# Additions tile by tile, early squares, half of two dense stages transposed by VectorE, and a new VectorE order in the last stage

## The chip, the cores and the metric

The kernel runs on one core of a Trainium2 chip. The time is the device time of one execution in microseconds; less is better. The core has TensorE (PE, matmuls; its weight loads are shown as PEld), VectorE (DVE), ScalarE (ACT), GpSimd (POOL, which here issues indirect DMAs) and SyncE (SP, which here issues all other DMAs). Each engine runs its own queue in order, and they wait for each other by semaphores.

## The reference

x has 50000 nodes of 128 features, there are 12500 edges sorted by destination, all in float32. Three layers of a graph network, then a second, single one, each with a residual and a layer norm:

```python
for l in range(3):
    msg = relu(h[src] + edge_attr)
    agg = segment_sum(msg, dst, n)
    z = (1.0 + eps[l]) * h + agg
    u = z @ W1[l] + b1[l]                       # 128 -> 256
    u = relu(gamma[l] * (u - u.mean(0)) * rsqrt(u.var(0) + 1e-5) + beta[l])
    h = relu(u @ W2[l] + b2[l])                 # 256 -> 128
    h_list.append(h)
x = layernorm(x + concatenate(h_list, 1) @ lin_w + lin_b)
h = x @ W.T
x = layernorm(x + h + segment_sum(h[src], dst, n))
```

## The kernel before

**Tiling.** Nodes go in 98 groups of 512 (four rows of 128 features in each of 128 partitions, 256 KB). Edges go in 98 tiles of 128, and tiles in chunks of 2, 5, twelve times 7, 4, 2 and 1 (`SIZES`). The code counts layers l = 0, 1, 2; the text says layers 1 to 3.

**Edge stage of a layer.** The batch norm's mean and variance of u are worked out from the sums z^T z and z, so that they are known before u is. For each group TensorE adds the squares h^T h (`gram_sums`, L971). For each tile: GpSimd gathers h[src] (`gather_src`, L493) into a ring of three chunk buffers, VectorE adds it to the edge attributes, a whole chunk at a time (`add_edge_attr`, L696), ScalarE takes the relu, a whole chunk at a time (`relu_msg`, L1180), TensorE sums the edges of each destination by a matmul with a comparison matrix (`sum_tile`, L1016). A destination can go on in the next tile: VectorE adds the first row of the sum into the next tile's first row (`inject`, L709), so that tiles form a chain from TensorE to VectorE and back. ScalarE copies the sum (`copy_total`, L1190), VectorE adds it to the gathered z rows (`add_total`, L718 in layer 1, L720 later) and makes the operand of a second matmul (`make_mix`, L725; `cross_tile`, L1021). In layer 1 the same loop also transposes x, multiplies it by the first part of lin_w, scales it and stores it (L681, L687, L987, L996). Then GpSimd puts the changed rows back into z in DRAM (`put_rows`, L531); SyncE loads a group of z only when the puts that concern it are done. In layers 2 and 3 SyncE starts to load h for the squares after all stores of h and z of the dense stage before; the loop of TensorE squares one group in each step and starts the tiles six steps later (`LEAD`).

**Dense stage of a layer.** Per group n: SyncE loads z (`load_z`), TensorE transposes it (`transpose_z`, L1040), ScalarE copies it out (`copy_zT`, L1196), TensorE multiplies by W1 (`up`, L1051), ScalarE applies scale, bias and relu (L1207), TensorE multiplies by W2 (`down`, L1057), ScalarE takes the relu (L1225), and TensorE transposes h back to rows (`rows_of_h`, L1065), which VectorE copies to `row` and, scaled, to `z_new` (`copy_h`, L778, L780). SyncE stores h by columns, h by rows and the new z. In each step TensorE's order is up(i), transpose_z(i + 1), rows_of_h(i - 2), down(i - 1). There are six buffers of z and two of zT. After its puts GpSimd gathers the rows of the new z for the next layer (`gather_dst`, L523), as far as they are stored.

In layer 3 z is transposed in another way: SyncE loads a group by four DMAs in which each run is 32 elements, so that a block transpose of 32x32 by VectorE (`transpose_blocks`, L793), issued four groups ahead, gives the whole transpose. TensorE there has `linear` (L1076) in the place of the transposes of h, and VectorE normalizes.

**Last stage.** A round (`final_steps`) treats one group and two tiles a and b: VectorE takes the reciprocal of the standard deviation of group g - 2 (`o_rstd`, L896), does tile work, takes statistics (L884, L891) of group g - 1; ScalarE normalizes (L1281) and takes the square roots (L1235). From a certain round on there are no tiles left (`alone`), and VectorE normalizes a quarter of the group (`normalize_part`, L903). At the end GpSimd puts the rows of the edges into the output (L571).

## Time and profile before

| | us |
|---|---|
| runs | 2493.62, 2490.56, 2496.9 (median 2493.62) |
| profiled execution | 2494.0, its span 2492.0 |
| PE busy | 2266.2 (91%) |
| PEld busy | 1644.0 (66%) |
| DVE busy | 1274.1 (51%) |
| ACT busy | 1218.0 (49%) |
| POOL busy | 1227.8 (49%) |

The shares are of the span and mix stages with different limits. The stages, from the span's start: edges 1 from 0 to 346 us, dense 1 to 780, edges 2 to 955, dense 2 to 1385, edges 3 to 1580, dense 3 to 2172, then the last stage. In a row of the timeline the first number is the start, the second the time from the first start to the last end of the merged instructions, xN their count; the brackets hold the engine's idle time ahead of it and who ended it. A float32 matmul shows as two instructions. "issue" is time in which the engine waited for nothing that the profile shows.

### The profile page before, as it was taken

To read this page: it belongs to the slowest core of one execution; us is meant where nothing else is said; L and a number is where in the kernel's file an instruction comes from. 1 tells how busy PE (TensorE), PEld (TensorE's weight loads), DVE (VectorE), ACT (ScalarE), POOL (GpSimd) and SP (SyncE) were. 2 spreads that over 40 slices of the span, in tenths; PEclk is the share of its full clock that TensorE was granted. 3 is DMA by queue.
4 is the path that set the end of the run, shared out by engine and by line. 5 is a ranking of instruction groups with operands and counts; after the bars stand their busy time and mean duration, and the time that the engine had idled before them with its cause. 6 is when DMAs were issued, how large, how long until landed. Compare 5 with 4: busy or idle time off the path is not lost.

```text
span 2492.0 us, 45577 instructions
## 1 busy us (share of the span) xinstructions
PE 2266.2 (91%) x12779; PEld 1644.0 (66%) x12779; DVE 1274.1 (51%) x4547; ACT 1218.0 (49%) x2782; POOL 1227.8 (49%) x1195
## 2 busy tenths in 40 slices
PE   6989979999997998999999699899999999977774
PEld 5989955555555995555555598566666666667763
DVE  4776633333332553333333356466666666668875
ACT  2333336666663334666666233333333334368884
POOL 6777657424313777724322577751123221177672
PEclk9999989999998998999999899899999999999998
DMA  7999948878777885877777787788889888666584
GB/s 238 294 324 315 339 157 279 273 261 277 261 259 237 262 258 179 283 265 268 272 255 247 244 265 217 192 245 225 223 230 242 227 230 232 202 199 196 179 273 156
DMA packets 556801, 609.33 MB, mean 245 GB/s; under 512 B 259851, under 2 KB 300014, under 8 KB 556554
## 3 DMA queue, kind: packets, MB, share of 16 engines
q1 hardware_dynamic: 518922, 534.31, 67.5%
q0 software_dynamic: 37632, 72.11, 10.0%
q8 instruction: 107, 1.75, 0.3%
q14 instruction: 140, 1.15, 0.1%
HBM read 328.73 MB, written 282.50 MB: 245 GB/s over the span
## 4 chain that ended last, share of the span: by engine, by line
PE 72%; DVE 7%; POOL 6%; issue 6%; ACT 4%; DMA 2%; SPq 0%; POOLq 0%; DVEq 0%; ACTq 0%
PE ps L1051 20%; PE ps L1057 20%; PE ps L1076 10%; PE ps L971 6%; PE ps L1040 3%; PE ps L1065 3%; POOL hd L523 2%; POOL got L493 2%; PE ps L1016 2%; PE ps L996 2%; PE ps L1021 1%; PE ps L1142 1%; DVE ea L696 1%; DVE ystat L884 1%; ACT ea L1180 1%
## 5 line engine op out<-in xcount | busy, mean ns | idle before, releaser
L523 POOL DMA_INDIRECT hd<-z_rows,dst_i x294 | 293.6, 998 | 900.8 <-DMA z_rows<-z_new 815.8
L1051 PE MATMUL ps<-zT,w 128*128 128x512 f32 x1176 | 559.0, 598 | 7.9 <-DVE zT L793 4.9
L1057 PE MATMUL ps<-vT,w 128*128 128x512 f32 x1176 | 553.3, 593 | 0.0
L1207 ACT ACTIVATE vT<-ps,bn_bias,bn_scale 128x512 f32<-128x512 f32 x588 | 448.7, 774 | 49.7 <-PE ps L1051 16.7
L778 DVE COPY row<-ps 128x512 f32<-128x512 f32 x196 | 135.5, 692 | 605.7 <-PE ps L1065 599.5
L1051 PEld LDWEIGHTS ps<-zT,w 128*128 128x128 f32 x1176 | 225.0, 192 | 291.1 <-issue 279.2
L531 POOL DMA_INDIRECT z_rows<-hd,put_i x294 | 289.0, 983 | 116.9 <-issue 83.8
L971 PE MATMUL ps<-xg 128*128 128x128 f32 (+1 forms) x2352 | 321.4, 282 | 20.8 <-DMA xg<-h_rows 20.8
L971 PEld LDWEIGHTS ps<-xg 128*128 128x128 f32 (+1 forms) x2352 | 297.0, 199 | 21.7 <-DMA xg<-h_rows 21.7
L1057 PEld LDWEIGHTS ps<-vT,w 128*128 128x128 f32 x1176 | 200.7, 191 | 141.1 <-issue 141.1
L1225 ACT ACTIVATE hT<-ps,b_c 128x512 f32<-128x512 f32 x194 | 133.3, 687 | 261.0 <-PE ps L1057 261.0
L493 POOL DMA_INDIRECT got<-h_rows,src_i x196 | 226.8, 1157 | 59.8 <-issue 59.1
L709 DVE SCALAR_TENSOR_TENSOR ea<-ps,cont,ea 1x128 f32<-1x128 f32 x336 | 113.6, 338 | 213.0 <-PE ps L1016 167.9
L1223 ACT ACTIVATE hT<-ps,b_c 128x512 f32<-128x512 f32 x98 | 67.3, 687 | 308.1 <-PE ps L1057 308.1
L824 DVE TENSOR_SCALAR z_new<-row,ystd,ynm 128x128 f32<-128x128 f32 x392 | 109.5, 348 | 199.8 <-DMA z_rows<-z_new 199.8
L1190 ACT ACTIVATE tot<-ps,rep_c 128x128 f32<-128x128 f32 x294 | 107.5, 366 | 180.2 <-DVE ea L709 167.0
L1040 PEld LDWEIGHTS ps<-ident,z 128*128 128x128 f32 x784 | 98.8, 142 | 116.9 <-issue 103.2
L1016 PE MATMUL ps<-ea,eq 128*128 128x128 f32 x678 | 137.1, 284 | 32.5 <-DVE ea L709 30.9
L1076 PEld LDWEIGHTS ps<-lin,got 128*128 128x128 f32 x784 | 126.2, 191 | 52.9 <-issue 49.6
L1076 PE MATMUL ps<-lin,got 128*128 128x128 f32 x784 | 151.7, 275 | 4.6 <-DMA xg<-y_rows 1.7
L1076 PE MATMUL ps<-lin,ea 128*128 128x128 f32 x784 | 151.6, 275 | 0.0
L1076 PE MATMUL ps<-lin,hT 128*128 128x128 f32 x784 | 151.6, 275 | 0.0
(171 smaller groups left out, 3787.1 us busy)
## 6 DMA issues: line engine op xcount, KB each, us to landing
z_rows<-z_new SPq DMA_DIRECT2D x344, 256.0 KB, 4.2
z<-z_rows SPq DMA_DIRECT2D x294, 256.0 KB
h_cols<-hT SPq DMA_DIRECT2D x196, 256.0 KB, 2.5
h_rows<-row SPq DMA_DIRECT2D x196, 256.0 KB, 2.7
xg<-h_rows SPq DMA_DIRECT2D x196, 256.0 KB
got<-h_cols SPq DMA_DIRECT2D x98, 256.0 KB
ea<-h_cols SPq DMA_DIRECT2D x98, 256.0 KB
xg<-y_rows SPq DMA_DIRECT2D x98, 256.0 KB
```

The costliest lines, as they stand in the source:

```text
L493: pool.indirect_dma_start(got[k][:, u, :], None, rows, bass.IndirectOffsetOnAxis(src_i[:, t:t + 1], 0), bounds_check=rows.shape[0] - 1, oo ...
L523: pool.indirect_dma_start(hd[:, t, :], None, rows, bass.IndirectOffsetOnAxis(dst_i[:, t:t + 1], 0), bounds_check=rows.shape[0] - 1, oob_is ...
L531: pool.indirect_dma_start(Z_flat, bass.IndirectOffsetOnAxis(put_i[:, t:t + 1], 0), hd[:, t, :], None, bounds_check=NODES - 1, oob_is_err=F ...
L778: dve.tensor_copy(row[k][:, :, :], psR[:, :].rearrange("p (r d) -> p r d", d=D)).then_inc(row_up, 1)
L971: last = pe.matmul(psG[:, 0:D], rows, rows, start=first, stop=final)
L1016: pe.matmul(total[:, 0:D], eq[:, t, :], rows[:, t - STARTS[c], :], start=True, stop=True).then_inc(tile_sum, 1)
L1040: last = pe.transpose(psZ[:, r * P:(r + 1) * P], z[q][:, r * D:(r + 1) * D], ident[:, :])
L1051: pe.matmul((psU0, psU1)[c][:, :], w1[:, c * D:(c + 1) * D], zT[n % 2][:, :], start=True, stop=True).then_inc(u_up, 1)
L1057: last = pe.matmul(psH[:, :], w2[:, c, :], vT[n % 2][:, c, :], start=c == 0, stop=c == 1)
L1076: last = pe.matmul(psL[g % 2][:, r * D:(r + 1) * D], cols[:, r * P:(r + 1) * P], lin[:, y, :], start=y == 1, stop=y == LAYERS)
L1207: act.activation(vT[n % 2][:, c, :], (psU0, psU1)[c][:, :], ACT.Relu, bias=bn_bias[:, c:c + 1], scale=bn_scale[:, c:c + 1]).then_inc(v_up, 1)
L1225: act.activation(hT[n % 2][:, :], psH[:, :], ACT.Relu, bias=b2_c[:, :], accum_out=h_sums[:, g:g + 1]).then_inc(hT_up, 1)
```

## The change

- `add_edge_attr` and `relu_msg` work on one tile instead of one chunk, three to five tiles ahead of the tile that is summed (`added`); who waits for a chunk's messages now waits for a tile's.
- In layers 2 and 3 TensorE squares 14 groups (`EARLY`) before the first tile and spreads the other 84 over the 98 tiles (`squared`); SyncE loads the first six groups of h and the first three chunks of edge attributes of the next layer in the second half of the dense stage before it, and no longer waits for all stores there.
- In layers 1 and 2 every odd group of the dense stage is loaded and transposed as in layer 3 (`by_blocks`); even groups stay with TensorE and ScalarE.
- In the last stage VectorE does tile a first, then `o_rstd`; in rounds without tiles, `o_rstd` and `normalize_part` stand behind the statistics of the next group.

Cut to its core:

```diff
+EARLY = 14
+def by_blocks(n):
+    return n >= GROUPS * (LAYERS - 1) or n % 2 == 1
+def blocks_through(n):
+    return sum(by_blocks(m) for m in range(n + 1))
+def plain_through(n):
+    return n + 1 - blocks_through(n)
+def z_landed(n):
+    return sum(64 if by_blocks(m) else 16 for m in range(n % ZS, n + 1, ZS))
+def squared(t):
+    return EARLY + max(t, 0) * (GROUPS - EARLY) // TILES
+def added(t):
+    return min(max(t + 3 + (t >= 8) + (t >= 12), 0), TILES)
@@ SyncE, load_z
-                if l == LAYERS - 1:
-                    if g >= ZS:
-                        sp.wait_ge(block_T, g - ZS + 1)
-                    else:
-                        sp.wait_ge(z_T, n - ZS + 1)
+                if n >= ZS:
+                    sp.wait_ge(z_T, plain_through(n - ZS))
+                    sp.wait_ge(block_T, blocks_through(n - ZS))
+                if by_blocks(n):
                     for b in range(4):
@@ SyncE, edge stage
-                if l:
-                    for k in range(2):
-                        sp.wait_ge(row_stored[k], 16 * PAIRS * l)
-                        sp.wait_ge(z_stored[k], 16 * PAIRS * l)
+                else:
+                    for g in range(XS, EARLY + XS - 1):
+                        load_h(l, g)
+                        if g == XS + 4:
+                            load_weights(l)
+                    for t in range(TILES):
+                        if t and t == STARTS[CHUNK_OF[t]] and CHUNK_OF[t] + RING - 1 < NSC:
+                            load_ea(l, CHUNK_OF[t] + RING - 1)
+                        for g in range(squared(t) + XS - 1, min(squared(t + 1) + XS - 1, GROUPS)):
+                            load_h(l, g)
@@ SyncE, dense stages 1 and 2
+                        j = i - GROUPS // 2
+                        if 0 <= j < XS:
+                            load_h(l + 1, j)
+                        elif XS <= j < XS + RING:
+                            load_ea(l + 1, j - XS)
@@ VectorE
-            def add_edge_attr(l, c):
+            def add_edge_attr(l, t):
...
-                dve.wait_ge(src_in[k], 16 * slot_tiles(n))
-                dve.wait_ge(ea_in[k], 16 * slot_chunks(n))
-                dve.tensor_tensor(ea[k][:, rows, :], ea[k][:, rows, :], got[k][:, rows, :], ALU.add).then_inc(msg_add, 1)
+                if u == 0:
+                    dve.wait_ge(src_in[k], 16 * slot_tiles(n))
+                    dve.wait_ge(ea_in[k], 16 * slot_chunks(n))
+                dve.tensor_tensor(ea[k][:, u, :], ea[k][:, u, :], got[k][:, u, :], ALU.add).then_inc(msg_add, 1)
...
-                    if -2 <= t < TILES - 2 and t + 2 == STARTS[CHUNK_OF[t + 2]]:
-                        add_edge_attr(l, CHUNK_OF[t + 2])
+                    for ahead in range(added(t - 1), added(t)):
+                        add_edge_attr(l, ahead)
...
                 if l < LAYERS - 1:
+                    for g in range(4):
+                        if by_blocks(l * GROUPS + g):
+                            transpose_blocks(l * GROUPS + g)
                     for g in range(GROUPS):
+                        if g + 4 < GROUPS and by_blocks(l * GROUPS + g + 4):
+                            transpose_blocks(l * GROUPS + g + 4)
                         copy_h(l, g)
@@ VectorE, last stage
-                if g >= 2:
+                tile_step(a)
+                if 2 <= g and not alone(g - 2):
                     o_rstd(g - 2)
-                tile_step(a)
-                if g >= 2 and alone(g - 2):
-                    normalize_part(g - 2)
                 if 1 <= g <= GROUPS:
                     o_stats(g - 1)
                 tile_step(b)
                 if 1 <= g <= GROUPS:
                     o_aggregate(g - 1)
+                if 2 <= g and alone(g - 2):
+                    o_rstd(g - 2)
+                    normalize_part(g - 2)
@@ TensorE, edge stages 2 and 3
+                    for g in range(EARLY):
+                        gram_sums(l, g)
+                    for t in range(TILES + 3):
+                        if t < TILES:
+                            sum_tile(l, t)
+                            for g in range(squared(t), squared(t + 1)):
+                                gram_sums(l, g)
+                        if t >= 3:
+                            cross_tile(l, t - 3)
@@ TensorE, dense stages
-                    if l < LAYERS - 1 and i + 1 < GROUPS:
+                    if i + 1 < GROUPS and not by_blocks(n + i + 1):
                         transpose_z(n + i + 1)
```

## Rows read from the trace of the kernel before

**Rows 1.** Busy time by stage: columns in the first line; x counts instructions.

```profile
core 0: us, PE busy (x) PEld busy (x) DVE busy (x) ACT busy (x) POOL busy (x), PEclk, DMA share, GB/s
0.00:346.00 346.00, 293.01 (x2467) 287.08 (x2467) 222.52 (x613) 109.78 (x315) 238.30 (x229) 0.95 0.84 284
346.00:780.00 434.00, 425.38 (x1568) 230.66 (x1568) 131.53 (x195) 275.59 (x491) 175.46 (x179) 0.99 0.76 259
780.00:955.00 175.00, 147.65 (x1187) 142.07 (x1187) 90.62 (x326) 50.13 (x116) 135.22 (x120) 0.93 0.79 238
2172.00:2492.00 320.00, 224.20 (x1673) 199.34 (x1671) 230.87 (x1350) 226.55 (x863) 199.15 (x201) 0.94 0.63 200
```

**Rows 2.** Timeline, TensorE, one group of the first dense stage: start us, us, work.

```profile
602.50 1.88 PE L1051 MATMUL ps<-zT,w 128*128 128x512 f32 x4
604.22 0.60 PE L1040 MATMUL ps<-ident,z 128*128 128x128 f32 x4
604.66 0.60 PE L1065 MATMUL ps<-ident,hT 128*128 128x128 f32 x4
605.10 1.88 PE L1057 MATMUL ps<-vT,w 128*128 128x512 f32 x4
606.81 1.88 PE L1051 MATMUL ps<-zT,w 128*128 128x512 f32 x4
```

**Rows 3.** Groups by form, last dense stage: the 32x32 block transposes.

```profile
L793 DVE STREAM_TRANSPOSE zT<-z 128x512 f32<-128x512 f32 x93 | 101.3, 1089 | 0.8 <-PE ps L1051 0.8
```

**Rows 4.** SyncE's DMA queue, 100 us of plain traffic, then 16 us of block loads.

```profile
q1 hardware_dynamic: 13354, 24.31, 69.3%
...
q1 hardware_dynamic: 9907, 1.23, 49.2%
```

**Rows 5.** Timeline, SyncE's queue, third dense stage: issue of one block load.

```profile
1703.45 2.58 SPq L352 DMA_DIRECT2D z<-z_rows  x4
```

**Rows 6.** Timeline, second edge stage: one addition of seven tiles, one of one.

```profile
864.03 2.04 POOL L493 DMA_INDIRECT got<-h_rows,src_i  x1 [0.30 <-issue]
864.12 1.07 DVE L696 TENSOR_TENSOR ea<-ea,got 128x896 f32<-128x896 f32 x1
866.27 0.34 DVE L709 SCALAR_TENSOR_TENSOR ea<-ps,cont,ea 1x128 f32<-1x128 f32 x1 [1.09 <-ACT ea L1180]
...
945.07 0.27 DVE L696 TENSOR_TENSOR ea<-ea,got 128x128 f32<-128x128 f32 x1
```

**Rows 7.** Timeline, second edge stage: first gather, first put, first dense matmul.

```profile
789.54 1.00 POOL L493 DMA_INDIRECT got<-h_rows,src_i  x1 [0.30 <-issue]
...
933.13 1.06 POOL L531 DMA_INDIRECT z_rows<-hd,put_i  x1 [0.30 <-DVE hd L720]
...
957.69 3.78 PE L1051 MATMUL ps<-zT,w 128*128 128x512 f32 x4 [0.68 <-ACT zT L1196]
```

**Rows 8.** Timeline, VectorE, first edge stage: three injections.

```profile
162.05 0.34 DVE L709 SCALAR_TENSOR_TENSOR ea<-ps,cont,ea 1x128 f32<-1x128 f32 x1 [0.90 <-PE ps L1016]
164.75 0.34 DVE L709 SCALAR_TENSOR_TENSOR ea<-ps,cont,ea 1x128 f32<-1x128 f32 x1 [0.90 <-PE ps L1016]
168.63 0.34 DVE L709 SCALAR_TENSOR_TENSOR ea<-ps,cont,ea 1x128 f32<-1x128 f32 x1 [1.09 <-ACT ea L1180]
```

**Rows 9.** Busy time by stage, 20 us of the first edge stage; columns as rows 1.

```profile
130.00:150.00 20.00, 19.02 (x170) 18.86 (x169) 13.51 (x37) 7.53 (x22) 15.72 (x15) 1.00 1.02 351
```

**Rows 10.** Timeline, VectorE, last stage: with tiles, then without.

```profile
2283.27 0.18 DVE L896 RECIPROCAL ystd<-ystd 128x4 f32<-128x4 f32 x1 [0.36 <-ACT ystd L1235]
2285.50 0.34 DVE L709 SCALAR_TENSOR_TENSOR got<-ps,cont,got 1x128 f32<-1x128 f32 x1 [0.24 <-PE ps L1016]
2286.95 0.18 DVE L896 RECIPROCAL ystd<-ystd 128x4 f32<-128x4 f32 x1 [0.36 <-ACT ystd L1235]
...
2421.68 0.18 DVE L896 RECIPROCAL ystd<-ystd 128x4 f32<-128x4 f32 x1 [0.36 <-ACT ystd L1235]
2423.82 0.18 DVE L896 RECIPROCAL ystd<-ystd 128x4 f32<-128x4 f32 x1 [0.36 <-ACT ystd L1235]
```

More of the change, by code:

```diff
@@ L488, in gather_src @@
                 if n >= RING:
-                    pool.wait_ge(msg_add, n - RING + 1)
+                    pool.wait_ge(msg_add, tiles_through(n - RING))
                 rows = H_flat[l]
@@ L768, in batch_norm, with transpose_blocks @@
                 return done[0]
+            def transpose_blocks(n):
+                dve.wait_ge(z_in[n % ZS], z_landed(n))
+                dve.wait_ge(u_up, 2 * max(n - 1, 0))
+                dve.transpose(zT[n % 2][:, :].rearrange("p (l c h) -> p h l c", l=4, c=32), z[n % ZS][:, :]).then_inc(block_T, 1)
             def copy_h(l, g):
@@ L781, in copy_h @@
                                   ALU.mult).then_inc(z_new_up, 1)
-            def transpose_blocks(g):
-                n = (LAYERS - 1) * GROUPS + g
-                q = n % ZS
-                before = 16 * len(range(q, n - g, ZS))
-                dve.wait_ge(z_in[q], before + 64 * len(range(q, n + 1, ZS)) - 4 * before)
-                if g >= 2:
-                    dve.wait_ge(u_up, 2 * (n - 1))
-                else:
-                    dve.wait_ge(u_up, 2 * (n - g))
-                dve.transpose(zT[n % 2][:, :].rearrange("p (l c h) -> p h l c", l=4, c=32), z[q][:, :]).then_inc(block_T, 1)
             def y_rstd(g):
@@ L1080, in _ @@
             for l in range(LAYERS):
-                for s in range(TILES + LEAD + 3):
-                    t = s - LEAD
-                    if 0 <= t < TILES:
-                        sum_tile(l, t)
-                    if l == 0 and s < FOURS:
-                        spread_ids(s)
-                    if l == 0 and s < GROUPS:
-                        transpose_x(s)
-                    if s < GROUPS:
-                        gram_sums(l, s)
-                    if l == 0 and 1 <= s < GROUPS + 1:
-                        linear_x(s - 1)
-                    if 0 <= t - 3 < TILES:
-                        cross_tile(l, t - 3)
+                if l == 0:
+                    for s in range(TILES + LEAD + 3):
+                        t = s - LEAD
+                        if 0 <= t < TILES:
+                            sum_tile(l, t)
+                        if s < FOURS:
+                            spread_ids(s)
+                        if s < GROUPS:
+                            transpose_x(s)
+                            gram_sums(l, s)
+                        if 1 <= s < GROUPS + 1:
+                            linear_x(s - 1)
+                        if 0 <= t - 3 < TILES:
+                            cross_tile(l, t - 3)
+                else:
+                    for g in range(EARLY):
+                        gram_sums(l, g)
+                    for t in range(TILES + 3):
+                        if t < TILES:
+                            sum_tile(l, t)
+                            for g in range(squared(t), squared(t + 1)):
+                                gram_sums(l, g)
+                        if t >= 3:
+                            cross_tile(l, t - 3)
                 batch_norm(l)
                 n = l * GROUPS
-                if l < LAYERS - 1:
+                if not by_blocks(n):
                     transpose_z(n)
@@ L1174, in copy_xT, with relu_msg @@
                     act.activation(to[:, :, 0:TAIL_P], of[:, :, 0:TAIL_P], ACT.Copy, accum_out=h_sums[:, g:g + 1]).then_inc(xT_up, 1)
-            def relu_msg(l, c):
-                n = l * NSC + c
-                k = n % RING
-                act.wait_ge(msg_add, n + 1)
-                act.activation(ea[k][:, 0:SIZES[c], :], ea[k][:, 0:SIZES[c], :], ACT.Relu).then_inc(msg_up, 1)
+            def relu_msg(l, t):
+                c = CHUNK_OF[t]
+                row = ea[(l * NSC + c) % RING][:, t - STARTS[c], :]
+                act.wait_ge(msg_add, l * TILES + t + 1)
+                act.activation(row, row, ACT.Relu).then_inc(msg_up, 1)
             def copy_total(l, t):
@@ L1243, in _ @@
                         copy_total(l, t)
-                    if -2 <= t < TILES - 2 and t + 2 == STARTS[CHUNK_OF[t + 2]]:
-                        relu_msg(l, CHUNK_OF[t + 2])
+                    for ahead in range(added(t - 1), added(t)):
+                        relu_msg(l, ahead)
                 act.wait_ge(bn_var_up, l + 1)
@@ L1248, in _ @@
                 n = l * GROUPS
-                if l < LAYERS - 1:
+                if not by_blocks(n):
                     copy_zT(n)
@@ L1256, in _ @@
                         relu_u(n + i)
-                    if l < LAYERS - 1 and i + 1 < GROUPS:
+                    if i + 1 < GROUPS and not by_blocks(n + i + 1):
                         copy_zT(n + i + 1)
```

61 lines of the change are left out of this document (30 added, 31 removed).

## The prediction

> **What bounds the kernel now.** I read the page first (span and slices), then the busy time by stage, then one period of each stage in the timeline, then who waits for whom, then the DMA queues. I count stages by layer: edges 1, dense 1, edges 2, dense 2, edges 3, dense 3, and the last stage. Stages that repeat a pattern stand once in the rows.
>
> In dense 1 TensorE is busy 425 of 434 us at full clock, while VectorE is busy 132 and ScalarE 276 [rows 1]. Its period is 606.81 - 602.50 = 4.31 us for a group: 1.72 of `up`, 0.44 of z's four transposes, 0.44 of h's four, 1.71 of `down` [rows 2]. Dense 2 is the same. So TensorE sets the pace, and only a matmul removed makes these stages shorter.
>
> In the edge stages no engine is full all the time [rows 1]. An addition of seven tiles takes 1.07 us; behind it `relu_msg` and then the injection of the next tile wait, 1.09 us of it in the row; an addition of one tile takes 0.27 [rows 6]. GpSimd issues one gather in 1.00 + 0.30 us [rows 7], but the gather that starts beside the seven-tile addition takes 2.04 [rows 6]. From the first gather to the first put there are 933.13 - 789.54 = 143.6 us, or 1.47 for each of 98 gathers; 24.6 us later the first dense matmul runs, behind 14 to 15 puts, their landing and the load of z [rows 7]. So the end of edges 2 and 3 hangs on GpSimd's queue. In edges 1 TensorE holds the pace: a step is 164.75 - 162.05 = 2.70 us, and the step at a new chunk 168.63 - 164.75 = 3.88 [rows 8].
>
> In the last stage VectorE is busiest, but only 231 of 320 us [rows 1]. A round of one group and two tiles takes 2286.95 - 2283.27 = 3.68 us, and in it VectorE waits 0.36 for ScalarE's square root and 0.24 for TensorE; without tiles a round takes 2.14, again with the 0.36 in it [rows 10].
>
> **The change part by part.** The profiled execution took 2494.0 us (span 2492.0), the median of the runs is 2493.62: the sum is made against 2494.0 and needs no correction.
>
> *Dense 1 and 2.* Of 98 groups 49 are transposed by VectorE. TensorE loses four transposes in each: 2 x 49 x 0.44 = 43.1 us [rows 2]. A pair of groups then takes 2 x 4.31 - 0.44 = 8.18 us. ScalarE loses a copy. VectorE gets one transpose of 1.09 us in a pair [rows 3] on top of 2 x 1.34 (131.5 / 98) [rows 1], so 3.8 of 8.18. In VectorE's order the transpose stands ahead of `copy_h` and waits for `up(g+2)`, behind which h's rows come only 0.44 us later: `copy_h` is about 0.65 us later than before, and TensorE asks for its end a step later. That is covered. SyncE's queue issues four DMAs in 2.58 us instead of one [rows 5]; behind them queue the stores of hT, h and z, but the load falls into the time in which SyncE waits for `relu_h` anyway. The bytes are the same, the packets are not: plain traffic takes 0.693 x 1600 / 13354 = 83 ns a packet, mostly 2 KB; block loads 0.492 x 256 / 9907 = 12.7 ns a packet of 128 bytes [rows 4]. So a plain load costs 128 x 83 / 16 = 0.66 us of all sixteen DMA engines, a block load 2048 x 12.7 / 16 = 1.63. DMA is busy 0.76 x 434 = 330 us in dense 1 [rows 1]; with 49 x 0.97 = 48 more it would be 378 of 412 us, 0.92. Tight, but six buffers of z lie between load and use. I take 42 us, 1 off for the starts. Bounds: 43 above; 21 below, if every second microsecond won is lost to late transfers.
>
> The Trainium skill (DMA: Bandwidth & Descriptors, Specifications) wants transfers of 512 bytes or more for line rate. The row agrees in direction, 128 bytes in 12.7 ns against 2 KB in 83. By that rule dense 1 and 2 would become DMA-bound; by the row they stay just below.
>
> *Edges 1.* Each later chunk costs 3.88 - 2.70 = 1.18 us of stall [rows 8]. With additions and relus three to five tiles ahead, one at a time, the stall goes: VectorE has 13.5 of 20 us busy [rows 9], and 0.27 more in a step leaves it below 2.70. Twelve chunks lie ahead of the last store of z, which releases the puts: 14 us. DMA is at a share of 1.02 and 351 GB/s here [rows 9], and the shorter chunk (7 x 2.70 = 18.9 us for 20.1) asks for 351 x 20.1 / 18.9 = 373, so I take 13. Bounds 4 and 15.
>
> *Edges 2 and 3.* GpSimd's long gathers go: twelve times 1.04 us, 143.6 - 12.5 = 131 us to the first put. The floor is 98 x 1.30 = 127.4, a gain of 16.2 for each of two layers. The cost on the other side is bounded by the rival below, 10 us lost for each. I take 11.5 twice, 23. Squares: the first 14 groups are squared ahead of the first tile, where TensorE waits for the first gather anyway; the work is moved, not removed, and since GpSimd's queue ends the stage I price it at 0. If GpSimd were faster than the tiles, it would be worth the nine squares that move, 9 x 0.88 = 8 us (a square is taken as twice the four transposes of [rows 2]). Early loads of h and edge_attr (nine transfers on SyncE's queue in the second half of dense 1 and 2, ahead of nothing but stores) cost 9 x 0.66 = 6 us of DMA time spread over nine groups, priced at 0 and in the bound of the dense stages. The ring condition on `msg_add` still asks for the last tile of a chunk, now added earlier. At the end of the stage the last five tiles follow the last addition, some 5 us, but the puts take 24.6 and cover them and the batch norm.
>
> *Last stage.* `o_rstd` moves behind `tile_step(a)`, so the square root has some three operations of about 0.27 us beside it: the wait of 0.36 goes, and the first addition of the round no longer stands behind the reciprocal, some 0.1 more. The 0.24 behind TensorE's tile sum stays. A round becomes 3.2. Over 49 full rounds that is 49 x 0.45 = 22; eight rounds with part of the tile work give 2; 34 rounds without tiles lose part of their 0.36, but ScalarE's normalization now waits for the part that VectorE does behind statistics, I take 0.12 each, 4. Sum 28. ScalarE is busy 227 of 320 us [rows 1], 0.71, or 2.6 of a round, so it comes next. Bounds 12 (ScalarE in the way after 0.2 us) and 36.
>
> Sum: 42 + 13 + 23 + 28 = 106 us; 2494 - 106 = **2388**.
>
> **Rivals.**
>
> *A. The port.* GpSimd's gather and VectorE's two-input operations keep each other out. For it: 2.04 us beside the 1.07 [rows 6]. Against it: the wait seems to come from the gather's start falling between two back-to-back VectorE operations. If each addition of 0.27 blocks a gather, seven cost 1.89 instead of 1.04: twelve chunks lose 10 us in each of two layers instead of gaining 11.5. 2388 + 43 = **2431**.
>
> The Trainium skill (SBUF — State Buffer, SBUF: two separate sides) says that the shared pair of ports is locked for a whole instruction, for VectorE operations with two SBUF inputs only against GpSimd ones that read SBUF, and that the other side blocks fully. By this rule A would hold; of the rows, the 2.04 agrees.
>
> *B. DMA-bound dense stages.* The 43 us are half lost: 2388 + 21 = **2409**.
>
> *C. ScalarE in the last stage.* Only 12 of 28 come: 2388 + 16 = **2404**.
>
> *D. Slower than before.* Place: SyncE's queue in dense 1 and 2. Mechanism: the 2.58 us issue [rows 5] of each block load stands wholly in the path of the store of h, and `copy_h` waits for it. A pair then takes 8.18 + 2.58 = 10.8 us: 98 x (10.8 - 8.62) = 214 us added, the other parts give 64: **2644**. It decides from 8.62 + 64 / 98 = 9.3 us a pair. Against it: the load's issue falls into SyncE's wait for `relu_h`, and no row of dense 3, where every group is loaded so, shows TensorE held up.
>
> *E. The change does not do what it says*, because in each stage the wait removed is replaced by another just as long: **2490**.
>
> **How the numbers follow.** Forecast 0.60, A 0.13, B 0.10, C 0.09, D 0.04, E 0.04. The range takes in all bounds above, 2494 - 119 = 2375, less 3 for squares that help, and reaches to A: 2372 to 2431. Outside lie D, E and pairs of rivals, under 0.2. Within 0.3% (7.5 us) is about what a measurement can tell from no change. Faster 0.92, same 0.04, slower 0.04.
>
> **What would show it.** Right: TensorE's period in dense 1 alternates 4.31 and 3.87 with L1051 without idle; no gather of 2.04 us, first put some 12 us sooner after the first gather; edges 1 without steps of 3.88; L896 without its 0.36 wait and rounds of 3.2. Wrong: TensorE idle behind `zT`, `row` or z in dense 1; gathers above 1.3 us in most tiles; ScalarE as the releaser of TensorE in the last stage. Most fragile is DMA at 0.92.

## The result: 1.4% faster, and why that is a third of what was forecast

| | before | after |
|---|---|---|
| runs beside each other, median | 2494.82 | 2459.68 |
| ratio | | 0.9864, 95% interval 0.9834 to 0.9893 |
| profiled execution, its span | 2494.0, 2492.0 | 2462.9, 2461.1 |
| edges 1 | 352.4 | 344.3 |
| dense 1 | 418.1 | 423.0 |
| edges 2 | 187.1 | 183.1 |
| dense 2 | 418.7 | 426.3 |
| edges 3 | 188.5 | 182.2 |
| dense 3 | 592.4 | 593.9 |
| last stage | 325.3 | 298.8 |

Times in us. Here a dense stage is counted from the start of its first `up` to the start of its last, and an edge stage is what lies between (both read from TensorE's timeline), so the borders lie some us beside the round ones of [rows 1]. The last stage here runs from the start of the last `up` of dense 3 to the end of GpSimd's last put; some 9.5 us more pass until the span ends, before and after. The change won 8.1 + 4.0 + 6.3 us in the edge stages and 26.5 in the last, and lost 4.9 + 7.6 in the two dense stages that it was to shorten by 21 each, and 1.5 in dense 3. The forecast was 2388, and its range ended at 2372 and 2431; the result lies outside. Three quarters of the miss of 72 us are one term: dense 1 and 2 were priced at -42 us and came at +12.5. Most of the rest is in edges 2 and 3.

In the changed kernel the lines to look for are L824 and L826 (`copy_h`), L1080 (`transpose_z`), L1091 (`up`), L1097 (`down`), L1105 (`rows_of_h`), L814 (block transposes), L380 and L383 (block load, which is the load of a group by four DMAs in runs of 128 bytes, and plain load of z), L388, L393 and L360 (stores of hT, h and z). Busy time by stage after; columns as [rows 1]:

```profile
core 0: us, PE busy (x) PEld busy (x) DVE busy (x) ACT busy (x) POOL busy (x), PEclk, DMA share, GB/s
0.00:344.00 344.00, 291.62 (x2471) 286.79 (x2471) 227.56 (x694) 125.95 (x397) 235.07 (x234) 0.95 0.84 288
344.00:767.00 423.00, 405.06 (x1344) 204.91 (x1345) 185.23 (x239) 247.28 (x434) 169.05 (x172) 0.99 0.89 266
767.00:950.00 183.00, 153.29 (x1217) 142.38 (x1215) 99.20 (x414) 70.16 (x206) 130.58 (x123) 0.95 0.75 227
2152.00:2461.00 309.00, 231.87 (x1753) 206.83 (x1751) 233.39 (x1391) 220.58 (x871) 201.36 (x203) 0.94 0.68 216
```

In dense 1 TensorE is no longer full: it is idle for 18 of 423 us, and 23 of 426 in dense 2. Who holds it up is in the groups of instructions between 450 and 700 us (columns: line, engine, work, count, busy us, mean ns, then the idle time ahead and its releasers), first before, then after:

```profile
L778 DVE COPY row<-ps 128x512 f32<-128x512 f32 x58 | 40.1, 692 | 171.6 <-PE ps L1065 171.6
```

```profile
L824 DVE COPY row<-ps 128x512 f32<-128x512 f32 x56 | 38.7, 692 | 122.3 <-DMA h_rows<-row 122.3
L1105 PE MATMUL ps<-ident,hT 128*128 128x128 f32 x224 | 34.5, 277 | 13.3 <-DVE z_new L826 13.0
```

Before, `copy_h` waited for TensorE alone. Now it waits for the store of h two groups back, which must leave the buffer `row`, and TensorE's next transposes of h wait for `copy_h`. One of the worst places, in TensorE's timeline:

```profile
578.46 1.88 PE L1091 MATMUL ps<-zT,w 128*128 128x512 f32 x4
583.36 0.72 PE L1105 MATMUL ps<-ident,hT 128*128 128x128 f32 x4 [3.02 <-DVE z_new L826]
583.87 3.53 PE L1097 MATMUL ps<-vT,w 128*128 128x512 f32 x4
587.24 1.88 PE L1091 MATMUL ps<-zT,w 128*128 128x512 f32 x4
```

The wait of 3.02 us costs twice: the `down` behind it takes 3.53 us for 1.88, at a granted clock of 0.53 (from 583.87 to 587.40 us). SyncE's queue in a calmer place, one pair of groups:

```profile
489.17 0.33 SPq L383 DMA_DIRECT2D z<-z_rows  x1
489.54 0.43 SPq L388 DMA_DIRECT2D h_cols<-hT  x1
490.02 0.43 SPq L393 DMA_DIRECT2D h_rows<-row  x1
490.49 0.50 SPq L360 DMA_DIRECT2D z_rows<-z_new  x1
491.11 2.82 SPq L380 DMA_DIRECT2D z<-z_rows  x4
493.98 0.62 SPq L388 DMA_DIRECT2D h_cols<-hT  x1
494.63 1.06 SPq L393 DMA_DIRECT2D h_rows<-row  x1
495.74 0.43 SPq L360 DMA_DIRECT2D z_rows<-z_new  x1
497.88 0.32 SPq L383 DMA_DIRECT2D z<-z_rows  x1
```

From one plain load to the next it needs 497.88 - 489.17 = 8.71 us, more than the 8.18 that TensorE needs for the pair. No row stands behind a wait for another engine. The one gap, 497.88 - 496.17 = 1.71 us, stands ahead of the load of every even group (some 1.9 us each time), and there the code reads two registers (`put_need`) for its next waits. So SyncE is full, and it runs a whole step behind: the 98 copies `row` and the 98 stores of h in the two timelines, taken in pairs, give 2.2 us from the end of a copy to the issue of its store before (median), and 4.5 us after. The next copy into that buffer, which waits for the store to land, starts 3.4 us after the store's issue. This lateness of h's store is used below as the measure; it was read in the same way in every run, and the values are those of dense 1.

### The profile page after: what moved, and what is told of

Read it like the earlier page. It is cut to its first block, busy times and chain, and to the rows that moved or that the text cites. A ratio compares the mean times of both kernels' runs of the same rounds, so it can differ in the third digit from the quotient of the medians.

```text
span 2461.1 us, 45760 instructions
## 1 busy us (share of the span) xinstructions
PE 2229.1 (91%) x12387; PEld 1592.5 (65%) x12387; DVE 1398.5 (57%) x4888; ACT 1207.4 (49%) x2927; POOL 1205.0 (49%) x1195
## 4 chain that ended last, share of the span: by engine, by line
PE 54%; DMA 11%; issue 9%; POOL 9%; DVE 8%; SPq 7%; ACT 2%; POOLq 1%; ACTq 0%; DVEq 0%
PE ps L1097 15%; PE ps L1091 14%; PE ps L1116 11%; POOL got L531 6%; DMA z_rows<-z_new 4%; DMA h_rows<-row 4%; PE ps L1011 3%; SPq L380 3%; PE ps L1036 2%; PE ps L1105 2%; DVE ystat L923 2%; POOL hd L561 2%; PE ps L1056 2%; DMA got<-h_rows,src_i 1%; DVE z_new L826 1%
## 5 line engine op out<-in xcount | busy, mean ns | idle before, releaser
L1091 PE MATMUL ps<-zT,w 128*128 128x512 f32 x1176 | 559.7, 599 | 10.5 <-DVE zT L814 9.1
L1097 PE MATMUL ps<-vT,w 128*128 128x512 f32 x1176 | 557.9, 597 | 0.0
L1091 PEld LDWEIGHTS ps<-zT,w 128*128 128x128 f32 x1176 | 226.0, 193 | 297.5 <-issue 282.0
L824 DVE COPY row<-ps 128x512 f32<-128x512 f32 x196 | 135.4, 691 | 405.7 <-DMA h_rows<-row 377.4
L1097 PEld LDWEIGHTS ps<-vT,w 128*128 128x128 f32 x1176 | 202.1, 192 | 142.5 <-issue 142.5
L814 DVE STREAM_TRANSPOSE zT<-z 128x512 f32<-128x512 f32 x196 | 216.8, 1106 | 92.8 <-PE ps L1091 56.7
L531 POOL DMA_INDIRECT got<-h_rows,src_i x196 | 213.7, 1090 | 62.5 <-issue 56.4
L1230 ACT ACTIVATE ea<-ea 128x128 f32<-128x128 f32 x294 | 90.1, 309 | 185.2 <-DVE ea L736 184.9
L1105 PEld LDWEIGHTS ps<-ident,hT 128*128 128x128 f32 x784 | 90.1, 141 | 113.2 <-issue 105.5
L826 DVE TENSOR_SCALAR z_new<-ps,self_w 128x512 f32<-128x512 f32 x196 | 146.1, 746 | 28.3 <-DMA z_rows<-z_new 26.3
L1105 PE MATMUL ps<-ident,hT 128*128 128x128 f32 x784 | 119.9, 276 | 43.7 <-DVE z_new L826 39.8
```

The lines of the kernel that those rows point to most:

```text
L531: pool.indirect_dma_start(got[k][:, u, :], None, rows, bass.IndirectOffsetOnAxis(src_i[:, t:t + 1], 0), bounds_check=rows.shape[0] - 1, oo ...
L814: dve.transpose(zT[n % 2][:, :].rearrange("p (l c h) -> p h l c", l=4, c=32), z[n % ZS][:, :]).then_inc(block_T, 1)
L826: dve.tensor_scalar(z_new[k][:, :, :], psR[:, :].rearrange("p (r d) -> p r d", d=D), self_w[:, l + 1:l + 2], None, ALU.mult).then_inc(z_ne ...
L1091: pe.matmul((psU0, psU1)[c][:, :], w1[:, c * D:(c + 1) * D], zT[n % 2][:, :], start=True, stop=True).then_inc(u_up, 1)
L1097: last = pe.matmul(psH[:, :], w2[:, c, :], vT[n % 2][:, c, :], start=c == 0, stop=c == 1)
L1105: last = pe.transpose(psR[:, r * D:(r + 1) * D], hT[n % 2][:, r * P:(r + 1) * P], ident[:, :])
```

## The experiments

All ratios are against the kernel before on the same chip, with 95% intervals. Where did the dense gain go? First the parts alone and left out.

**Without blocks in dense 1 and 2.**

```diff
-    return n >= GROUPS * (LAYERS - 1) or n % 2 == 1
+    return n >= GROUPS * (LAYERS - 1)
```

> The changed kernel, but dense 1 and 2 transpose every group with TensorE and ScalarE as before; all other parts stay. The changed kernel's dense stages took 423.0 and 426.3 us from the first to the last `up`, those of before 418.1 and 418.7. Theory 1 (the block loads cost more than the 43 us of transposes that they save, through late stores of h): both fall back to about 418 to 420 and the whole is at 2462.9 - 5 - 7 = 2451 us, faster than the changed kernel. Theory 2 (the early loads of the next layer's h and edge attributes hurt the dense stages): they are here too, so the dense stages stay above 420 and the stalls of TensorE behind `z_new` stay; whole 2460 or above. Theory 3 (blocks are worth their 21 us a stage, something else took it): 2462.9 + 43 = 2500.

Measured 2454.00, ratio 0.9824 (0.9808 to 0.9841): the blocks, added last, cost some 10 us. Dense 1 and 2 took 418.3 and 418.5, as before, and with the early loads in them TensorE never waited for `z_new`.

**Blocks alone** (`by_blocks` and its waits put into the kernel before, nothing else).

> The kernel of before with nothing but the transposition by blocks of every odd group in dense 1 and 2; no early loads, additions by chunk, old last stage. Theory 1 (block loads alone cause the late stores): dense 1 and 2 at 420 to 426 us as in the changed kernel, whole 2494 + 0 to 13 = 2494 to 2507. Theory 2 (it takes the early loads as well): dense 1 and 2 near 97 x 4.09 = 397 to 405 us, whole 2454 to 2470. My prediction had 2452 for this kernel.

Measured 2491.87, 0.9977 (0.9968 to 0.9987): 5.7 us won instead of 42. Dense 415.0 and 418.7; TensorE waits 11.2 and 15.3 us for `z_new`. The blocks lose their gain by themselves, and the early loads take 10 to 16 us more.

**Long rows.** Four DMAs for each odd group as in the change, but of 2048-byte rows.

```diff
+if n < GROUPS * (LAYERS - 1):
+    sp.dma_start(z[q][32 * b:32 * (b + 1), :], Z[ORDER[g]][32 * b:32 * (b + 1), :]).then_inc(z_in[q], 16)
```

> The changed kernel, but the four DMAs of a block load in dense 1 and 2 bring whole rows of 2048 bytes (32 partitions each) instead of runs of 128 bytes; VectorE's transposes are the same instructions, on wrongly laid out data, so what is computed from those groups is not the reference. It takes away the 2048 small packets and keeps the four issues. Theory 1a (the small packets' time, on the DMA engines or on the way to them, is what makes stores late): DMA share falls from 0.89 to about 0.76, TensorE no longer waits for `z_new`, each dense stage takes about 400 us, whole 2462.9 - 23 - 26 = 2414. Theory 1b (four issues instead of one are enough to hold SyncE's queue): a load's four issues still take 2.5 us or more, gain under 10 us.

Measured 2414.98, 0.9669 (0.9646 to 0.9692); dense 400.9 and 399.6. It fitted my theory of the DMA engines' time to the microsecond. But it changed two things: four issues took 2.01 us of SyncE in the row below (2.11 in the median of dense 1) instead of 2.6 to 4.4 (median 2.79), and h's store was 2.2 us late, as before.

```profile
606.75 2.01 SPq L381 DMA_DIRECT2D z<-z_rows  x4
```

**The four DMAs of a block load spread** between the stores.

```diff
 store_hT(l, i - 2)
+load_block(*rest, 1)
 store_h(l, i - 3)
+load_block(*rest, 2)
 store_z(l + 1, i - 3)
+load_block(*rest, 3)
```

> The changed kernel, but in dense 1 and 2 the four DMAs of a block load are no longer issued in one go: one stands where the load stood, one behind the store of hT, one behind the store of h, one behind the store of z. Same packets, same bytes. Theory 1c (stores are late because SyncE's queue stands 2.6 to 4.4 us in one piece in front of them): each waits at most a quarter of that, TensorE's 18 and 23 us behind `z_new` mostly go, whole 2462.9 - 30 = 2433. Theory 1a (DMA engines are short of time, whatever the order): dense stages stay at 418 to 426 us, whole within 8 us of 2463.

Measured 2460.26, 0.9858 (0.9841 to 0.9874), dense 416.3 and 425.8, lateness 3.9 us: dense 1 is 6.7 us shorter, but the whole takes as long as the changed kernel (2459.68). The order does not give back what was lost.

**ScalarE issues the store of hT.**

```diff
-sp.dma_start(HT[l + 1][g], hT[k][:, :]).then_inc(hT_stored[k], 16)
+act.dma_start(HT[l + 1][g], hT[k][:, :]).then_inc(hT_stored[k], 16)   # behind relu_h
```

> The changed kernel, but in dense 1 and 2 the store of hT is issued by ScalarE, which makes hT, on its own queue, right behind `relu_h`. SyncE issues one DMA less for each group and the store of h has one less transfer ahead of it in its own queue; bytes and packets are the same. Theory 1a (time of the DMA engines, spent on 128-byte packets): little changes in the dense stages, 415 to 426 us, whole 2450 to 2466. Theory 1d (place in one queue: the store of h lands late because it stands behind hT and the blocks in one row): TensorE's waits for `z_new` go, dense stages near 405, whole 2430. ScalarE pays about 0.4 us a group for the issue out of its idle time, nothing by either theory.

Measured 2422.03, 0.9705 (0.9679 to 0.9730); dense 405.1 and 403.4, lateness 1.3. Same bytes, same packets, and the DMA share between 450 and 700 us rose from 0.90 to 0.94 while TensorE got nearly full. The theory that the DMA engines' time is the bound fell here. I took the separate row of transfers for the cause.

**No early loads.**

```diff
-if 0 <= j < XS:
-    load_h(l + 1, j)
-elif XS <= j < XS + RING:
-    load_ea(l + 1, j - XS)
```

> The changed kernel, but the first six groups of h and three chunks of edge attributes of the next layer are loaded at the start of the edge stage, not in the second half of the dense stage. The squares before the first tile stay. Theory 1a: the nine early loads cost 6 us of DMA time in a stage that has none to spare, so each of dense 1 and 2 gains 6 to 8 us (to 415 and 418, as in the kernel with blocks alone), and edges 2 and 3 lose at most the landing of the first loads, 2 to 4 us each. Whole 2462.9 - 14 + 6 = 2455. Rival (early loads cost nothing, because they only use time between transfers): dense stages unchanged and edges 2 and 3 longer, whole 2463 to 2470.

Measured 2449.56, 0.9822 (0.9805 to 0.9838); dense 416.3 and 418.4: 6.7 and 7.9 us less, as expected, for nine DMAs fewer.

**Long rows and one more load.**

```diff
+sp.dma_start(got[m % RING][:, 0:6, :], x[768 * (g // 2):768 * (g // 2) + 768, :]) # reshaped
```

> Block loads in rows of 2048 bytes as in the run with long rows (wrong layout, so what is computed is not the reference), and with each of them one further load of 384 KB in rows of 3072 bytes into a buffer that is free then. It costs the sixteen DMA engines about 128 x 126 ns / 16 = 1.0 us for each pair of groups, as much as the small packets cost over long ones (1.63 - 0.66 = 0.97), but with no small packet. Theory 1a (what counts is the time taken from the DMA engines): dense stages go back from 400 to 415 to 425 us, whole 2415 + 30 to 50 = 2445 to 2465. Rival (small packets hurt by themselves, by their number or the way they are issued): dense stages stay near 400 to 405, whole 2415 to 2425.

Measured 2492.15, 0.9985 (0.9973 to 0.9997), dense 436.1 and 441.4, lateness 3.5. All of the gain went, and more. But the run adds an issue to SyncE as well as DMA time (share 0.95), so it does not tell the two apart.

**h and z ahead of hT**, in one queue.

```diff
+store_h(l, i - 3); store_z(l + 1, i - 3)
 store_hT(l, i - 2)
-store_h(l, i - 3); store_z(l + 1, i - 3)
```

> The changed kernel, but in dense 1 and 2 SyncE issues in each step first the stores of h and z, then that of hT (before: hT, h, z). One queue as in the changed kernel, same DMAs. Theory 1e (it is what stands ahead of h in the row that counts): h's store goes out a transfer earlier, TensorE waits less for `z_new`, dense stages at 405 to 412 us, whole about 2435. Theory 1d (a separate queue is what counts; in one row the order changes nothing, because each transfer still has a whole period's transfers ahead of it): dense stages at 418 to 426 us, whole 2455 to 2465.

Measured 2459.48, 0.9865 (0.9845 to 0.9885); dense 419.4 and 425.9. The same loss, but with another victim:

```profile
L1105 PE MATMUL ps<-ident,hT 128*128 128x128 f32 x224 | 35.6, 282 | 11.9 <-ACT hT L1275 11.6
```

TensorE now waits for hT, whose buffer is not free: ScalarE waits 29.7 us for the stores of hT between 450 and 700 us. Whoever stands last in SyncE's step is late.

**A small load in the place of hT's store**, which ScalarE issues.

```diff
+sp.dma_start(small[k][:, :], x[P * (m % GROUPS):P * (m % GROUPS) + P, 0:16])
```

> The changed kernel with ScalarE issuing the store of hT, as in the run that took 2422.03, and in the place where SyncE issued that store it now issues a load of 64 bytes for each of 128 partitions into a small buffer that nobody reads: one issue of about 0.4 us, 8 KB instead of 256 KB. It gives SyncE its issue time back and keeps the transfers of hT out of its row. Theory 1d (the row of transfers counts): dense 1 and 2 stay at 403 to 408 us, whole 2418 to 2430. Theory 1f (only SyncE's time to issue counts, since all queues share the same sixteen DMA engines): the dense stages go back to 415 to 426 us, whole 2445 to 2465.

Measured 2477.48, 0.9932 (0.9916 to 0.9949); dense 429.0 and 436.2, lateness 4.2 again. hT's 256 KB are still in the other queue, and 8 KB in SyncE's undo it all. To issue them took SyncE 57.3 us in dense 1, the stores of hT in the changed kernel 56.2. In SyncE's timeline, at the place of the pair shown above, where the stores of hT took 0.43 and 0.62:

```profile
489.41 0.43 SPq L390 DMA_DIRECT2D small<-in_x  x1
493.84 0.62 SPq L390 DMA_DIRECT2D small<-in_x  x1
```

Nor do the small load's packets of 64 bytes fill the DMA engines: they took 4.9 of 250 us between 450 and 700, at a DMA share of 0.90 as in the changed kernel. So what counts is not bytes, but one more issue in this queue. The time fell outside what either theory gave: it lost 17 us more than the changed kernel. In the profiled executions dense 1 and 2 together are 16 us longer than in the changed kernel, and SyncE's issues of block loads there take 13 us more (147.1 + 149.0 for 140.5 + 142.8). With ScalarE's store alone they took 147.2 + 148.2 too; why they are longer is not settled. The Trainium skill (DMA: Bandwidth & Descriptors, Rules for kernel authors) says that spreading DMAs over the issuing engines gives no bandwidth and saves only sequencer issue time. These runs agree, and here this time is what decides.

**No register reads from group 36 on.** All DMAs stay.

```diff
+if g == 36:
+    for k in range(2):
+        sp.wait_ge(put_done[k], 8 * CT * CHUNKS * (l + 1))
-if g % 2 == 0:
+if g % 2 == 0 and g < 36:
     for k in range(2):
         need = sp.value_load(put_need[0:1, k, g // 2:g // 2 + 1], ...)
```

> The changed kernel, but from group 36 of each dense stage on, SyncE no longer reads two registers ahead of each even load of z to learn how many puts it must wait for: it waits once for all puts of the layer, which are done by then (last put at 444.5 us, group 36 is loaded at about 474). All DMAs, their order and their queue stay. Theory S (SyncE's own time is full: 0.74 issue and 0.23 in those reads): a pair of groups needs 1.9 us less of SyncE, so in the last two thirds of dense 1 and 2 TensorE's waits for `z_new` end; two thirds of the 26 and 30 us lost there come back, dense stages at 401 to 409 us, whole 2462.9 - 36 = 2427, range 2418 to 2436. Theory 1a or 1d (DMA engines, or the row of transfers): nothing changes, 2455 to 2466.

Measured 2435.30, 0.9763 (0.9740 to 0.9785); dense 409.3 and 408.5, lateness 2.7. No transfer was touched, and 24 us came back: neither the DMA engines nor the number of transfers in the row explains that, SyncE's time does. The gap ahead of the load of an even group fell from about 1.9 us to 0.1. The longest row in the waits of SyncE's queue between 450 and 700 us shows the room (columns: waited for, us, times, longest), before, after the change, then in this run:

```profile
SPq L362 <- ACT hT L1225: 85.2, 53, 2.5
```

```profile
SPq L388 <- ACT hT L1275: 5.0, 13, 0.7
```

```profile
SPq L392 <- ACT hT L1279: 28.4, 30, 2.1
```

**Both**, with early loads and early squares as in the change.

> The same, and ScalarE issues the store of hT; early loads and early squares stay. Theory S: SyncE has about 2.8 us a pair to spare, so the early loads cost the dense stages nothing: 396 to 399 us each (97 x 4.09 = 396.7), whole 2400 to 2408. Theory 1a (the early loads' DMA time still counts where the DMA share is 0.94): dense stages at 402 to 405 us as in the run with the store alone, whole 2416 to 2424.

Measured 2408.24, 0.9647 (0.9618 to 0.9675); dense 395.8 and 399.9, where 97 periods of 4.09 are 396.7. Lateness 0.03 us. Between 450 and 700 us:

```profile
450.00:700.00 250.00, 250.00 (x855) 129.90 (x854) 112.68 (x154) 150.03 (x275) 81.08 (x82) 1.00 0.95 289
```

TensorE is full at a DMA share of 0.95, the share at which the run with one more load lost 77 us against the one without it (2492.15 for 2414.98). So the DMA engines' time was not the bound. In dense 2 TensorE still waits 2.5 us for `z_new`. The Trainium skill's rule that transfers want 512 bytes or more for line rate (DMA: Bandwidth & Descriptors, Specifications) led the prediction to call these stages DMA-bound by that rule; this run does not show it. What the small packets cost, as far as these runs tell, is the time that SyncE takes to issue them.

**Controls and the other parts.** The store of hT by ScalarE in the kernel before:

> The kernel of before with nothing but the store of hT issued by ScalarE in dense 1 and 2. Theory 1d (the queue only matters since the block loads stand in it; before, TensorE never waited for a store in these stages): no change, 2490 to 2498. Rival (the other queue is worth something by itself, and the gain of the run with it says nothing on the block loads): 2460 to 2485.

Measured 2493.10, 0.9991 (0.9981 to 1.0001): nothing. SyncE's queue had 85.2 us of waiting between 450 and 700 us before, so it had time to spare.

The last stage's order alone:

> The kernel of before with nothing but VectorE's new order in the last stage. My forecast for this part was 28 us, from bounds of 12 and 36; the changed kernel's last stage was 298.8 us after 325.3, 26.5 less. Theory (the order alone does it): last stage 297 to 300, whole 2494 - 27 = 2467. Rival (the rest of the change, which leaves other contents in DMA queues at the stage's start, has a share): gain under 20 us.

Measured 2470.63, 0.9901 (0.9885 to 0.9918), 24.7 us; its last stage took 300.9.

Additions by tile alone:

> The kernel of before with nothing but additions and relus of one tile at a time, three to five tiles ahead; six steps of squares before the first tile as before, no early loads, old last stage, no blocks in dense 1 and 2. My forecast for it was 13 us in edges 1 and 11.5 in each of edges 2 and 3, together 36. The changed kernel had 8.1 less in edges 1, and 143.6 became 138.3 and 143.0 became 137.9 from the first gather to the first put. Theory P (the additions are all there is in the edge stages; a long gather of 2.04 us gives way to some 15 of about 1.5): gain 8 + 5 + 5 = 18 us, whole 2476. Rival (a part of it came from the early squares and loads): gain under 12 us, first gather to first put stays above 141.

Measured 2474.53, 0.9912 (0.9895 to 0.9928), 21.9 us. 341.9 for edges 1; from first gather to first put 136.7 and 138.0. Long gathers fell to 4 and 5 of 98, fewer than expected, and yet the stage did not follow. Its last gather (GpSimd's timeline, edges 2):

```profile
910.24 1.03 POOL L498 DMA_INDIRECT got<-h_rows,src_i  x1 [0.30 <-issue]
916.53 1.45 POOL L498 DMA_INDIRECT got<-h_rows,src_i  x1 [5.25 <-DVE ea L703]
```

It waits 5.25 us for a slot of the ring, so GpSimd had overtaken the tiles. In the same run, where nothing disturbs them, an injection follows the last at 1.34 us (VectorE's timeline):

```profile
850.50 0.34 DVE L716 SCALAR_TENSOR_TENSOR ea<-ps,cont,ea 1x128 f32<-1x128 f32 x1 [0.40 <-PE ps L1023]
851.84 0.34 DVE L716 SCALAR_TENSOR_TENSOR ea<-ps,cont,ea 1x128 f32<-1x128 f32 x1 [0.39 <-PE ps L1023]
```

At that step 98 tiles would take 131.3 us. But 1.34 was the usual step before the change too. Over the whole of edges 2 the 97 injections of this run took 926.73 - 789.88 = 136.9 us, 1.43 a step, while GpSimd's gathers with their gaps of 0.30 needed only 101.9 + 97 x 0.30 = 131.0. Here the chain of tiles is the pace, and not GpSimd's own time.

Additions of one column instead of 128, in the changed kernel:

> The changed kernel, but each addition of edge attributes covers 1 of 128 columns: the other 127 keep the edge attribute alone, so what is computed is not the reference. The instruction, its waits and its place stay, its 0.27 us shrink to about 0.1. Theory P (a gather whose start falls among back-to-back two-input operations of VectorE waits for their end; additions make that row of operations longer): gathers above 1.3 us fall from 15 to at most 8 of 98 in edges 2 and 3, first gather to first put 138 becomes 134 to 136. Rival (long gathers come from DMA traffic or from GpSimd's own work): still 12 to 17 long gathers and 137 to 139 us.

One run, 2458.57. Long gathers 7 and 10 for 15 and 14, first gather to first put 134.8 in both layers for 138.3 and 137.9. The additions have a part in the gathers' length; with them nearly gone a half of the long gathers is left, and whose they are stays open.

Early squares and loads alone:

> The kernel of before with nothing but early squares (14 ahead of the first tile) and early loads in dense 1 and 2. I had priced this part at 0. Theory (0 without block loads in the queue; DMA share goes from 0.77 to 0.80 and TensorE never waits): 2488 to 2497. Rival (it loses by itself 3 to 10 us): above 2499.

Measured 2486.71, 0.9964 (0.9953 to 0.9974): 9.0 us, where I had 0 and the rival a loss. Edges 2 and 3 took 182.4 and 183.6. The gathers of edges 2 took 108.3 us for 113.7, and from first gather to first put 138.2 us passed for 143.6, though additions still cover whole chunks. Why gathers are shorter there no run settles.

The changed kernel with hT's store by ScalarE and without early loads:

> The changed kernel with two edits that were seen alone: ScalarE issues the store of hT, and the next layer's first loads are issued at the start of the edge stage. Theory (both act on the same queueing of h's store; what the first left, 6.3 and 4.6 us of TensorE waiting, mostly goes): dense 1 and 2 at 399 to 402 us, whole 2412 to 2418, 4 to 10 below the run with the first edit alone. Rival (with the store of hT on its own queue the early loads cost nothing any more, and at the start of the edge stage they are in the way): whole 2420 to 2426.

Measured 2407.37, 0.9649 (0.9632 to 0.9665); dense 396.2 and 396.2, TensorE waits for nothing. That is below the range of 2412 to 2418 that I gave it. And the same with the old order of squares:

> The fastest kernel so far (ScalarE issues the store of hT, no early loads), but with the squares of edges 2 and 3 in the order of before: six steps of one square each, then one square for each tile. Theory (early squares are worth nothing, since GpSimd's queue ends the stage; the nine squares that move are hidden): within 5 us, 2402 to 2412. Rival 1 (without them gathers meet fewer back-to-back VectorE operations, as in the run with additions alone, 4 and 5 long gathers for 14): 4 to 8 us faster, 2399 to 2403. Rival 2 (tiles run late behind the squares and the ring waits for them): 6 us or more slower, above 2413.

Measured 2405.71, 0.9638 (0.9614 to 0.9662). The two and the run with both reliefs can't be told apart; all three beat the changed kernel by 2%. Once the additions go by tile, early squares are worth nothing.

## Why the prediction was wrong, step by step

**Dense 1 and 2, the step that failed.** The 43 us of transposes were sized rightly: with SyncE relieved, each stage took 396.2, against 97 x 4.31 = 418 before. What failed was the cover: "the load falls into the time in which SyncE waits for `relu_h` anyway", with "four DMAs in 2.58 us instead of one" [rows 5] beside it and no sum of SyncE's own time. A sum would have warned of it. Before, a pair of groups took SyncE 3.5 us for its eight issues (167.8 us in dense 1), 0.3 between them and 1.8 for the register reads, 5.6 of 8.62. With a block load of 2.58 in the place of a plain load of 0.4 that is 7.8 of 8.18: just below, with nothing left for longer issues. And they were longer: in the pair shown above the block load took 2.82 and two stores behind it 0.62 and 1.06, and the pair 8.71. The time that looked like waiting was in part those reads, which the profile shows as a gap and not as work. I also looked at the wrong buffers. Six of z lie between load and use, but `row` and `z_new` have two, and their stores stand in the same queue.

That was the mechanism of rival D, at a smaller price: it had the whole 2.58 us in the path and 10.8 us a pair; there were some 3 us of slack, and the pair came at 2 x 423.0 / 97 = 8.72. I gave it 0.04 on the ground that no row of dense 3 showed TensorE held up, but there a group takes 592.4 / 97 = 6.1 us for a queue that has other work. Rival B had 21 of the 54.5 us that these stages missed, and the wrong resource: the DMA share of 0.92 that I called most fragile was near (0.89, and 0.95 without harm).

**Early loads, priced at 0.** Wrong both ways: nine more issues cost 6.7 and 7.9 us of dense time in the full queue, and the squares and loads were worth 9 us alone. Together with additions by tile that 9 is not there a second time.

**Edges 1: 13 forecast, 8.1 measured** (7 to 11 over the runs). The step of 3.88 [rows 8] is gone; injections come every 2.70 us (VectorE's timeline, below). But two steps of 4.75 and 4.64 us are left, which end at 123.21 and 144.02 and cost 4.0 us over 2.70. In both the injection stands behind an addition that waits for its gather (the first line). My sum had taken the stall of each chunk as gone and asked only whether VectorE has time, not whether the gathers have landed when additions go three to five tiles ahead:

```profile
123.00 0.29 DVE L736 TENSOR_TENSOR ea<-ea,got 128x128 f32<-128x128 f32 x1 [2.75 <-DMA got<-in_x,src_i]
...
162.89 0.34 DVE L749 SCALAR_TENSOR_TENSOR ea<-ps,cont,ea 1x128 f32<-1x128 f32 x1 [0.71 <-PE ps L1056]
165.59 0.34 DVE L749 SCALAR_TENSOR_TENSOR ea<-ps,cont,ea 1x128 f32<-1x128 f32 x1 [0.71 <-PE ps L1056]
168.28 0.34 DVE L749 SCALAR_TENSOR_TENSOR ea<-ps,cont,ea 1x128 f32<-1x128 f32 x1 [0.70 <-PE ps L1056]
```

**Edges 2 and 3: 11.5 each forecast, 4.0 and 6.3 measured.** The gathers of 2.04 us [rows 6] are gone, but 15 of some 1.5 us came (GpSimd's timeline):

```profile
842.32 0.99 POOL L531 DMA_INDIRECT got<-h_rows,src_i  x1 [0.30 <-issue]
843.62 1.62 POOL L531 DMA_INDIRECT got<-h_rows,src_i  x1 [0.30 <-issue]
```

98 gathers take 106.6 us for 113.7, in edges 2. That is what rival A forecast, in part: it took back nearly a half of the 12.5 us that the twelve long gathers gave, not more than all of it. That additions have a share in it the run with one column shows; that it is the port no run shows. From first gather to first put 138.3 us passed for 143.6, of which GpSimd's own time is 106.6 + 97 x 0.30 = 135.7, and a wait of 2.15 for a slot of the ring comes on top. So in the changed kernel the gathers' length is still the bound. The floor of 127.4 that I took could not have been reached either way: when gathers were shorter, the tile chain held the stage at 136.9.

**Last stage: 28 forecast, 26.5 measured.** The reciprocal has no wait ahead of it, and a round takes 2275.08 - 2271.89 = 3.19 us for the 3.2 forecast (VectorE's timeline, below). Most full rounds before took 3.61, so each gained 0.42; the 3.68 of [rows 10] was one of the longer ones. Rounds without tiles went from 2.14 to 2.03 in the mean, as forecast. Here mechanism and size held.

```profile
2271.89 0.16 DVE L935 RECIPROCAL ystd<-ystd 128x4 f32<-128x4 f32 x1
2274.42 0.34 DVE L749 SCALAR_TENSOR_TENSOR got<-ps,cont,got 1x128 f32<-1x128 f32 x1 [0.30 <-PE ps L1056]
2275.08 0.16 DVE L935 RECIPROCAL ystd<-ystd 128x4 f32<-128x4 f32 x1
```

Rival C, ScalarE, did not come. **The parts don't add up:** alone they give 5.7 + 9.0 + 21.9 + 24.7 = 61 us, together 34 (2494 x 0.0136). Some 12 are won twice by squares and additions (61.3 - 5.7 - 43.9), and 16 are lost where the blocks meet the other parts: without the early loads 10 of them are back (0.9822 for 0.9864).

## What to carry to other kernels

Sum the time of the issuing engine's queue for one period as you do for TensorE, with every issue, every register read and every gap, before you call a load hidden. Ask of each transfer in that queue how many buffers its slowest reader has, not only its own. And when an experiment fits a theory to the microsecond, look for what else it changed: only the runs that put one 8 KB issue back and that took the register reads away told issue time from transfers.

## What the runs showed of the hardware

- The issue of four DMAs with 128-byte runs took 2.58 us in dense 3 [rows 5], and 2.57 to 4.43, in the median 2.79, in dense 1 of the changed kernel (the longest, in SyncE's timeline, below); with 2048-byte rows 2.11 in the median. An issue is not a constant. The DMA share alone does not set it: over dense 1 it is 0.89 both in the changed kernel, where the median is 2.79, and in the run with the small load, where it is 3.01.

```profile
602.22 4.43 SPq L380 DMA_DIRECT2D z<-z_rows  x4
```

- Two register reads with their waits cost SyncE some 1.9 us, and stand in no row. Without them the same place took 0.1 us.
- After stalls of 2.22, 2.38 and 3.02 us TensorE's next `down` took 3.42, 3.29 and 3.53 us for 1.88, after one of 2.72 us and those of 0.9 to 1.7 us it took 1.88. The granted clock in the three slow ones was 0.55, 0.55 and 0.53, so TensorE ran them mostly at the lower of its two levels (1.2 GHz, for 2.4); in the one behind 2.72 us it was 1.00. Between 546 and 596 us, where two of them lie, it was 0.93 in the mean, and 1.00 in the calm 50 us before. Why 2.22 us cost a `down` and 2.72 did not is open.
